# A fused two-layer kernel on one core: 28 of the 32 results are stored from GpSimd's queue instead of ScalarE's

## The chip, the core and the metric

The kernel runs on one core of one Trainium2 chip. The metric is the device time of one execution in microseconds (us). A core has five engines with an instruction stream of their own: TensorE (PE in the profile, its weight loads PEld), VectorE (DVE), ScalarE (ACT), GpSimd (POOL) and SyncE (SP). They meet in semaphores: one instruction adds to a semaphore, and another waits until it has reached a number. A DMA is started by an instruction on an engine's stream and adds 16 to its semaphore when the data have landed. SBUF is the on-chip memory of 128 partitions, PSUM the 8 accumulation banks.

## The reference

```python
x = x + _L0_cond_ref(x, itok_B_0_7, L0_cond_W, L0_cond_Wr, L0_cond_A, L0_cond_B)
x = x + _L1_cond_ref(x, itok_B_0_15, L1_cond_weight)

def _L1_cond_ref(x, adapter_ids, weight):
    w = weight[adapter_ids]
    return jnp.einsum('bsi,boi->bso', x, w)
```

x is 8 rows (sequences) of 256 tokens by 1024 features in float32. The first layer is a dense 1024 by 1024 product with a routed low-rank addition. The second layer, which this change is about, picks one 1024 by 1024 matrix of 16 for each row and adds x times its transpose to x. The kernel gets the "x +" by adding the identity to the matrix.

## The kernel before

The first layer takes the first 217 us, and the change leaves it alone. The second layer (W1 in the code) follows on TensorE without a gap. Its work is cut like this:

- A **result** o (0 to 31) is a block of 128 tokens by 512 output features of one row of x. There are 4 results a row: two halves of the features (a **group** of W1, g = o // 2), and in each half two blocks of tokens (t). A result is 24 matmuls: 8 blocks of the contraction by 3 products of high and low parts (lines 1419 to 1421). The operands are split into high and low so that the product keeps float32's precision. Result 31 is done in two pieces of 256 columns.
- A **tile** n (0 to 63) is 128 rows of output features of W1, 8 for each row of x, 4 for each group. A tile goes through a chain of five steps on five engines: SP loads it in 4 DMAs (line 429) into one of 5 raw slots (the slot of tile n - 5 must be free, that is transposed); GpSimd adds the ones of the identity's 128 by 128 block (`add_ones`, line 512); VectorE transposes it (`turn_w1`, line 759); ScalarE copies the high part (`high_w1`, line 1106); VectorE subtracts to get the low part (`low_w1`, line 765). TensorE can begin the two results of a group when the last of its 4 tiles has its low part (`w1_ready`).
- Once a row, ScalarE and VectorE also split x itself (`x1_high` line 1097, `x1_low` line 749), and ScalarE starts the load of a later row's x from where the first layer kept it (`load_x1`, lines 1080 and 1084).

The order on each engine is written out by hand, and each engine keeps it. On VectorE it is turn n, low n - 1, turn n + 1, low n, and so on, with `x1_low` behind low n - 1 where n is 18, 26, ... On ScalarE each result o has two `high_w1` (tiles 10 + 2o and 11 + 2o), then `put_out(o)`: wait until TensorE is done with the result, copy its PSUM bank into one of 4 places of `sums13`, wait for that copy, start the store (lines 1123 and 1127). On GpSimd the stage holds nothing but the 64 `add_ones`, in order, each waiting only for its load.

Where the stage is tight is fixed by two orders. Since low 12 + 2o needs high 12 + 2o, and that stands behind `put_out(o)` on ScalarE, tile 14 + 2o can't be transposed before the copy of result o. And the buffers of the split W1 are 3 groups.

Of the kernel before, what the change touches and what calls it, by code (L numbers as in the profile page):

```python
# [5 lines left out]
def cond_resid_kernel(nc, x, lang_ids, adapter_ids, w0, wr, a, b, w1, out):  # L6
# [7 lines left out]
    NB, T, D = x.shape  # L14
    E, R, _ = a.shape
    NA = w1.shape[0]
    P = 128
    Q = 4
    S = P // Q
    DQ = D // Q  # L20
    M = D // P
# [3 lines left out]
    TT = T // P  # L25
# [33 lines left out]
    def x_item(s, h, t):  # L59
        return ("x", s, h, t)  # L60

    GROUPS = 3
    NW1 = NB * M
    L1_OUTS = NB * 2 * TT
    OUTS = 4
# [60 lines left out]
    out_rows = out.rearrange("n t d -> (n t) d")  # L126
# [6 lines left out]
    with ctx:  # L133
        def sb(name, shape, dt=F32):
            return ctx.enter_context(nc.sbuf_tensor(name, shape, dt))

        def sem(name):
            return ctx.enter_context(nc.semaphore(name))
# [15 lines left out]
        sums13 = sb("sums13", [P, HM, HALF])  # L154
# [38 lines left out]
        def quarter_w(i, r, of=turned_wf):  # L193
            return of[:, r + (HM if i in (4, 5) else 0), (HALF if i in (3, 4) else 0):][:, 0:HALF]
# [21 lines left out]
        def half_x(h, t, last):  # L216
            return tokens_f[:, h * XT + t, last * HALF:(last + 1) * HALF]
# [20 lines left out]
        def sides(p):  # L238

            kind = p[0]  # L240
            if kind in ("xl", "xr"):
                t, h = p[1], kind == "xr"
                cut, ms = slice(t * P, (t + 1) * P), slice(h * HM, (h + 1) * HM)
                return (half_x(0, t, h).rearrange("p (m f) -> p m f", m=HM), early_hi[:, ms, cut], early_lo[:, ms, cut])
            if kind in ("wl", "wr"):
                i, r = (1, p[1]) if kind == "wl" else (2, p[1])
                return turned_wf[:, r, (i - 1) * HALF:i * HALF], u_whole(i, 0)[:, r], u_whole(i, 1)[:, r]
            if kind == "b":
                return b_whole, bT_hi, bT_lo
            if kind == "bd":  # L250
                return bd_sum, bd_hi[:], bd_lo[:]
            if kind == "u":
                _, i, r = p
                return s2_sum(r) if i == 6 else quarter_w(i, r), u_part(i, r, 0), u_part(i, r, 1)
            _, s, i, k = p
            if (s, i) == (0, 6):
                return t2_early[:, :, k * P:(k + 1) * P], t2_by_tile(k, 0), t2_by_tile(k, 1)
            if i in (1, 2):
                return quarter_x(0, (HM if i == 2 else 0) + k), unit(s, i, k, 0), unit(s, i, k, 1)
            src = unit(s, i, k, 1, ring_f) if i == 6 else own_place(i, k, tokens_f)  # L260
            return src, x_part(s, i, k, 0), x_part(s, i, k, 1)
# [91 lines left out]
        l1_ready = sem("l1_ready")  # L353
        l1_copied = sem("l1_copied")
        stored = [sem(f"stored{s}") for s in range(OUTS)]

        def quarter_at(s, quarter, r):
            return 16 * s + HM * QUARTERS.index(quarter) + r
# [4 lines left out]
        def featured_at(s, h, t):  # L363
            return GT * s + XT * h + t
# [48 lines left out]
        def raw_tile(slot):  # L413
            return raw[:, slot] if slot < RAW else ring_f[:, 2 * (slot - RAW):2 * (slot - RAW) + 2]\
                .rearrange("p s f -> p (s f)")

        def result_parts(o):
            parts = 2 if o == L1_OUTS - 1 else 1
            return [slice(n * HALF // parts, (n + 1) * HALF // parts) for n in range(parts)]

        def l1_bank(o):
            return banks[:, (o + 4) % 8, :]
# [75 lines left out]
        @block.gpsimd  # L498
        def _(pool):
            nc.gpsimd.memset(wr_raw, 0.0).then_inc(wr_zeroed, 1)  # L500
            nc.gpsimd.memset(ident[:], 0.0).then_inc(consts, 1)
            nc.gpsimd.iota(iota_i[:], [[1, E]], base=0, channel_multiplier=0).then_inc(consts, 1)
            pool.wait_ge(consts, 1)
            nc.gpsimd.affine_select(out=ident[:], in_=ident[:], compare_op=ALU.not_equal, fill=1.0, base=0,
                                    pattern=[[-1, P]], channel_multiplier=1).then_inc(consts, 1)
            pool.wait_ge(consts, 3)
            nc.gpsimd.tensor_copy(iota_f[:], iota_i[:]).then_inc(setup, 1)
            def add_ones(item):
                m = item[1] % M
                spot = raw_tile(SLOT[item]).rearrange("p (q j) -> p q j", q=Q)[:, :, m * S:(m + 1) * S]  # L510
                pool.wait_ge(raw_loaded[SLOT[item]], FILLS[item] * (Q * 16))
                nc.gpsimd.tensor_tensor(spot, spot, ident[:].rearrange("p (q j) -> p q j", q=Q), ALU.add)\  # L512
                    .then_inc(ones_added, 1)

            def make_t1(t):
                pool.wait_ge(transposed, TURN_AT[x_item(0, 1, t)] + 1)
                pool.wait_ge(featured, featured_at(0, 0, t) + 1)
                if t == 0:
                    pool.wait_ge(lo_done, LOW_AT["wr", 0] + 1)
                else:  # L520
                    pool.wait_ge(t2_done, t)
                nc.gpsimd.tensor_tensor(half_x(0, t, 0), half_x(1, t, 0), half_x(0, t, 0), ALU.subtract)\
                    .then_inc(t1_done, 1)

            def make_s3(r):
                pool.wait_ge(transposed, TURN_AT["w", HM + r] + 1)
                pool.wait_ge(lo_done, LOW_AT["wl", r] + 1)
                if r == 0:
                    pool.wait_ge(t2_done, XT)
                else:  # L530
                    pool.wait_ge(s2_done, r)
                a11, a21 = quarter_w(7, r), quarter_w(5, r)
                nc.gpsimd.tensor_tensor(a11, a11, a21, ALU.subtract).then_inc(s3_done, 1)

            def low(p):
                pool.wait_ge(hi_done, PIECE_AT[p] + 1)
                src, high_part, low_part = sides(p)
                nc.gpsimd.tensor_tensor(low_part, src, high_part.bitcast(F32), ALU.subtract).then_inc(pool_lo_done, 1)

            low(("xl", 1))
            low(("xl", 2))
            pool.wait_ge(diagonal, 3)
            low(("wr", 1))
            pool.wait_ge(lo_done, LOW_AT["wl", 3] + 1)
            low(("wr", 2))
            pool.wait_ge(lo_done, LOW_AT["xr", 1] + 1)
            low(("wr", 3))
            pool.wait_ge(lang_loaded, 16)  # L550
            nc.gpsimd.tensor_copy(lang_f[:], lang_i[:]).then_inc(setup, 1)
            for t in range(XT):
                make_t1(t)
            for r in range(HM - 1):
                make_s3(r)

            for n in range(NW1):
                add_ones(("w1", n))

        @block.vector  # L560
        def _(dve):
# [388 lines left out]
        def _(act):  # L950
# [156 lines left out]
                    .then_inc(w1_hi_done, 1)  # L1107

            def put_out(o):
                row, half, t = o // (2 * TT), o // TT % 2, o % TT  # L1110
                s = o % OUTS
                act.wait_ge(l1_ready, o + 1)
                if o < OUTS:
                    act.wait_ge(summed_up, added_at(1, "22", HM - 1) + 1)
                else:
                    act.wait_ge(stored[s], o // OUTS * 16)
                dst = out_rows[row * T + t * P:row * T + (t + 1) * P, :]\
                    .rearrange("p (q h f) -> h p q f", q=Q, h=2)[half]
                parts = len(result_parts(o))
                for n in range(parts):  # L1120
                    ks, fs = slice(n * HM // parts, (n + 1) * HM // parts), slice(n * P // parts, (n + 1) * P // parts)
                    act.wait_ge(l1_ready, o + n + 1)
                    nc.scalar.activation(sums13[:, s].rearrange("p (q k s) -> p q k s", q=Q, k=HM)[:, :, ks],
                                         l1_bank(o + n).rearrange("p (k q s) -> p q k s", q=Q, k=HM)[:, :, ks],
                                         ACT.Copy).then_inc(l1_copied, 1)
                    act.wait_ge(l1_copied, o + n + 1)
                    act.dma_start(dst[:, :, fs], sums13[:, s].rearrange("p (q f) -> p q f", q=Q)[:, :, fs])\
                        .then_inc(stored[s], 16)

            for t in range(XT):  # L1130
                high(("xl", t))
# [97 lines left out]
            for o in range(L1_OUTS):  # L1229
# [4 lines left out]
                row, last = o // (2 * TT), o % (2 * TT)  # L1234
# [4 lines left out]
                elif last == 2 * TT - 1 and row + 2 < NB:  # L1239
                    x1_high(row + 2)  # L1240
            for s in range(OUTS):
                act.wait_ge(stored[s], sum(len(result_parts(o)) for o in range(s, L1_OUTS, OUTS)) * 16)

        @block.tensor
        def _(pe):
# [203 lines left out]
```

## Time and profile before

| | us |
|---|---|
| three runs, median (lowest to highest) | 396.9 (396.72 to 397.14) |
| the profiled execution, its own time | 396.9 |
| its span from the first to the last instruction | 395.1 |
| TensorE busy in it | 389.8 (99%) |
| VectorE busy | 307.9 (78%) |
| ScalarE busy | 173.8 (44%) |
| GpSimd busy | 60.7 (15%) |

[...] The 1.8 us between span and time lie outside the first and the last instruction. Shares over the whole span mix two layers, so the rows below are taken from the second layer, 217 to 395 us, wherever possible.

### The profile page before, as it was taken

To read this page: it belongs to the slowest core of one execution; us is meant where nothing else is said; L and a number is where in the kernel's file an instruction comes from. 1 tells how busy PE (TensorE), PEld (TensorE's weight loads), DVE (VectorE), ACT (ScalarE), POOL (GpSimd) and SP (SyncE) were. 2 spreads that over 40 slices of the span, in tenths; PEclk is the share of its full clock that TensorE was granted. 3 is DMA by queue.
4 is the path that set the end of the run, shared out by engine and by line. 5 is a ranking of instruction groups with operands and counts; after the bars stand their busy time and mean duration, and the time that the engine had idled before them with its cause. 6 is when DMAs were issued, how large, how long until landed. Compare 5 with 4: busy or idle time off the path is not lost.

```text
span 395.1 us, 5948 instructions
## 1 busy us (share of the span) xinstructions
PE 389.8 (99%) x1888; PEld 329.9 (83%) x1888; DVE 307.9 (78%) x415; ACT 173.8 (44%) x245; POOL 60.7 (15%) x86
## 2 busy tenths in 40 slices
PE   8999999999999999999999999999999999999996
PEld 8888988888889888888888888888888888888886
DVE  3899998988554757048877967999999999999600
ACT  3362283554400243254275334555665656556411
POOL 3134300000000000000110211332321231312000
PEclk9999999999999999999999999999999999999999
DMA  7999750113776100009492999999999999897212
GB/s 202 226 224 216 109 147 2 53 55 107 234 217 165 25 1 0 2 1 247 130 330 71 274 265 273 274 253 278 259 280 291 286 267 302 256 268 166 80 53 55
DMA packets 88129, 68.60 MB, mean 174 GB/s; under 512 B 16386, under 2 KB 87074, under 8 KB 87586
## 3 DMA queue, kind: packets, MB, share of 16 engines
q1 hardware_dynamic: 61472, 46.59, 49.2%
q10 hardware_dynamic: 26626, 21.64, 17.9%
q8 instruction: 15, 0.25, 0.3%
q14 instruction: 16, 0.13, 0.1%
HBM read 53.51 MB, written 14.68 MB: 173 GB/s over the span
## 4 chain that ended last, share of the span: by engine, by line
PE 97%; DMA 1%; SPq 1%; issue 0%; DVE 0%; ACT 0%
PE banks L1421 15%; PE banks L1419 15%; PE banks L1420 15%; PE banks L1282 13%; PE banks L1284 13%; PE banks L1283 13%; PE banks L1275 6%; PE banks L1260 2%; PE banks L1296 2%; PE banks L1293 2%; PE banks L1295 2%; DMA sums<-in_L_cond_Wr_dram 1%; PE banks L1314 0%; SPq L436 0%; SPq L483 0%; SPq L429 0%
## 5 line engine op out<-in xcount | busy, mean ns | idle before, releaser
L1282 PE MATMUL banks<-ring,weights 128*128 128x512 f32 x192 | 75.2, 392 | 0.0
L1420 PE MATMUL banks<-weights,tokens 128*128 128x512 f32 (+1 forms) x184 | 69.9, 380 | 0.0
L1421 PE MATMUL banks<-weights,tokens 128*128 128x512 f32 (+1 forms) x184 | 69.9, 380 | 0.0
L1419 PE MATMUL banks<-weights,tokens 128*128 128x512 f32 (+1 forms) x184 | 69.9, 380 | 0.0
L1106 ACT ACTIVATE weights<-weights_f 128x1024 fp32r<-128x1024 f32 x44 | 46.6, 1061 | 50.1 <-DVE weights_f L759 49.3
L512 POOL TENSOR_TENSOR raw<-raw,ident 128x128 f32<-128x128 f32 x42 | 30.0, 714 | 219.2 <-DMA raw<-in_L_cond_weight_dram 219.1
L759 DVE STREAM_TRANSPOSE weights_f<-raw 128x1024 f32<-128x1024 f32 x42 | 51.7, 1232 | 8.2 <-POOL raw L512 7.7
L765 DVE TENSOR_TENSOR weights<-weights_f,weights 128x1024 fp32r<-128x1024 f32 x44 | 52.7, 1198 | 0.7 <-ACT weights L1106 0.6
L1284 PE MATMUL banks<-ring,turned_w 128*128 128x512 f32 x128 | 49.8, 389 | 0.0
L1283 PE MATMUL banks<-tokens,weights 128*128 128x512 f32 x128 | 49.8, 389 | 0.0
L1282 PEld LDWEIGHTS banks<-ring,weights 128*128 128x128 f32 x192 | 36.0, 188 | 7.6 <-issue 0.3
L1420 PEld LDWEIGHTS banks<-weights,tokens 128*128 128x128 f32 x184 | 34.6, 188 | 6.6
L1419 PEld LDWEIGHTS banks<-weights,tokens 128*128 128x128 f32 x184 | 34.6, 188 | 6.5
L1421 PEld LDWEIGHTS banks<-weights,tokens 128*128 128x128 f32 x184 | 34.6, 188 | 6.5
L1005 ACT ACTIVATE ring<-tokens_f 128x512 fp32r<-128x512 f32 x40 | 22.5, 621 | 28.0 <-PE banks L1284 23.6
L1106 ACT ACTIVATE turned_w<-weights_f 128x1024 fp32r<-128x1024 f32 x20 | 21.2, 1061 | 23.3 <-DVE weights_f L759 23.2
L1419 PE MATMUL banks<-turned_w,tokens 128*128 128x512 f32 x80 | 31.1, 389 | 0.0
L1420 PE MATMUL banks<-turned_w,tokens 128*128 128x512 f32 x80 | 31.1, 389 | 0.0
L1421 PE MATMUL banks<-turned_w,tokens 128*128 128x512 f32 x80 | 31.1, 389 | 0.0
L1284 PEld LDWEIGHTS banks<-ring,turned_w 128*128 128x128 f32 x128 | 24.0, 188 | 5.0
L1283 PEld LDWEIGHTS banks<-tokens,weights 128*128 128x128 f32 x128 | 24.0, 188 | 5.0
L759 DVE STREAM_TRANSPOSE weights_f<-ring_f 128x1024 f32<-128x1024 f32 x22 | 27.0, 1228 | 0.0
(131 smaller groups left out, 626.0 us busy)
## 6 DMA issues: line engine op xcount, KB each, us to landing
raw<-in_L_cond_weight_dram SPq DMA_DIRECT2D x168, 128.0 KB, 5.2
ring_f<-in_L_cond_weight_dram SPq DMA_DIRECT2D x88, 128.0 KB, 5.5
out_dram<-sums ACTq DMA_DIRECT2D x31, 256.0 KB, 5.6
raw<-in_x_dram SPq DMA_DIRECT2D x48, 128.0 KB, 3.3
x_kept<-stage ACTq DMA_DIRECT2D x24, 256.0 KB, 3.1
raw<-in_L_cond_W_dram SPq DMA_DIRECT2D x16, 128.0 KB, 3.4
turned_w_f<-in_x_dram SPq DMA_DIRECT2D x12, 128.0 KB, 3.4
ring_f<-in_L_cond_W_dram SPq DMA_DIRECT2D x12, 128.0 KB, 3.6
```

Of the source, the lines that this page charges most:

```text
L512: nc.gpsimd.tensor_tensor(spot, spot, ident[:].rearrange("p (q j) -> p q j", q=Q), ALU.add)\
L759: nc.vector.transpose(w1_turn(n).rearrange("p (m q s) -> p q m s", m=M, q=Q), raw_tile(SLOT[item]).rearrange("p (q m j) -> p q m j", q=Q, ...
L765: nc.vector.tensor_tensor(w1_dest(n, 1), w1_turn(n).rearrange("p (m f) -> p m f", m=M), w1_dest(n, 0).bitcast(F32), ALU.subtract).then_inc ...
L1005: nc.scalar.activation(sides(p)[1], sides(p)[0], ACT.Copy).then_inc(hi_done, 1)
L1106: nc.scalar.activation(w1_dest(n, 0), w1_turn(n).rearrange("p (m f) -> p m f", m=M), ACT.Copy)\
L1275: mm = nc.tensor.matmul(ps, xT[:, m, :], fac[:, m, 0:FC], start=m == 0, stop=m == M - 1)
L1282: nc.tensor.matmul(ps, u_hi, x_hi, start=first and k == 0, stop=False, skip_group_check=True)
L1283: nc.tensor.matmul(ps, u_hi, x_lo, start=False, stop=False, skip_group_check=True)
L1284: nc.tensor.matmul(ps, u_lo, x_hi, start=False, stop=k == HM - 1, skip_group_check=True)\
L1419: nc.tensor.matmul(ps, x_hi, w_hi, start=m == 0, stop=False)
L1420: nc.tensor.matmul(ps, x_hi, w_lo, start=False, stop=False)
L1421: mm = nc.tensor.matmul(ps, x_lo, w_hi, start=False, stop=m == M - 1)
```

## The change

The store of results 0 to 27 is no longer started by ScalarE behind its copy but by GpSimd. ScalarE's `put_out` keeps the copy. The last four results (five DMAs, since result 31 is in two pieces) stay as they were, with a semaphore of their own. On GpSimd the stores are put into the list of `add_ones`: the first 12 tiles, then for each result o the tiles 12 + 2o and 13 + 2o, then a wait for the copy of result o, then its store.

```diff
@@ -353,6 +353,7 @@
         stored = [sem(f"stored{s}") for s in range(OUTS)]
+        stored_last = sem("stored_last")
@@ -417,6 +418,10 @@
+
+        def out_place(o):
+            row, half, t = o // (2 * TT), o // TT % 2, o % TT
+            return out_rows[row * T + t * P:row * T + (t + 1) * P, :].rearrange("p (q h f) -> h p q f", q=Q, h=2)[half]
@@ -554,8 +559,17 @@
-            for n in range(NW1):
+
+            for n in range(M + 4):
                 add_ones(("w1", n))
+            for o in range(L1_OUTS):
+                for n in range(M + 4 + 2 * o, M + 6 + 2 * o):
+                    if n < NW1:
+                        add_ones(("w1", n))
+                if o < L1_OUTS - OUTS:
+                    pool.wait_ge(l1_copied, o + 1)
+                    pool.dma_start(out_place(o), sums13[:, o % OUTS].rearrange("p (q f) -> p q f", q=Q))\
+                        .then_inc(stored[o % OUTS], 16)
@@ -1123,9 +1134,10 @@
-                    act.wait_ge(l1_copied, o + n + 1)
-                    act.dma_start(dst[:, :, fs], sums13[:, s].rearrange("p (q f) -> p q f", q=Q)[:, :, fs])\
-                        .then_inc(stored[s], 16)
+                    if o >= L1_OUTS - OUTS:
+                        act.wait_ge(l1_copied, o + n + 1)
+                        act.dma_start(out_place(o)[:, :, fs], sums13[:, s].rearrange("p (q f) -> p q f", q=Q)[:, :, fs])\
+                            .then_inc(stored_last, 16)
@@ -1239,7 +1251,8 @@
             for s in range(OUTS):
-                act.wait_ge(stored[s], sum(len(result_parts(o)) for o in range(s, L1_OUTS, OUTS)) * 16)
+                act.wait_ge(stored[s], (L1_OUTS // OUTS - 1) * 16)
+            act.wait_ge(stored_last, sum(len(result_parts(o)) for o in range(L1_OUTS - OUTS, L1_OUTS)) * 16)
```

GpSimd's stream in the second layer before, at tiles 19 to 24 (raw and ring_f are the raw slots, with the semaphore of each slot's load behind):

```order
L512 TENSOR_TENSOR ring_f<-ring_f,ident 128x4x32 [waits raw_loaded3]
L512 TENSOR_TENSOR ring_f<-ring_f,ident 128x4x32 [waits raw_loaded4]
L512 TENSOR_TENSOR raw<-raw,ident 128x4x32 [waits raw_loaded0]
L512 TENSOR_TENSOR raw<-raw,ident 128x4x32 [waits raw_loaded1]
L512 TENSOR_TENSOR raw<-raw,ident 128x4x32 [waits raw_loaded2]
L512 TENSOR_TENSOR ring_f<-ring_f,ident 128x4x32 [waits raw_loaded3]
```

The same place in the changed kernel, tile 19 and then stores 3, 4 and 5 with the tiles 20 to 23 between them:

```order
L517 TENSOR_TENSOR ring_f<-ring_f,ident 128x4x32 [waits raw_loaded3]
L571 DMA out_dram<-sums 512x1x128 [waits l1_copied]
L517 TENSOR_TENSOR ring_f<-ring_f,ident 128x4x32 [waits raw_loaded4]
L517 TENSOR_TENSOR raw<-raw,ident 128x4x32 [waits raw_loaded0]
L571 DMA out_dram<-sums 512x1x128 [waits l1_copied]
L517 TENSOR_TENSOR raw<-raw,ident 128x4x32 [waits raw_loaded1]
L517 TENSOR_TENSOR raw<-raw,ident 128x4x32 [waits raw_loaded2]
L571 DMA out_dram<-sums 512x1x128 [waits l1_copied]
```

An `add_ones` that waited only for its load now also stands behind a store, and that store waits for ScalarE's copy. A store writes 512 separate stretches of 128 floats.

ScalarE's stream before, from the copy of result 4 to the store of result 6 (L1106 is `high_w1`, L1084 a load of x):

```order
L1123 ACTIVATE sums<-banks 128x512 [waits l1_ready,stored0]
L1127 DMA out_dram<-sums 512x1x128 [waits l1_copied]
L1084 DMA lora_g_f<-x_kept 128x1024 [waits kept2,kept1,kept3,kept0,x1_ready]
L1106 ACTIVATE turned_w<-weights_f 128x8x128 [waits l1_ready,transposed] x2
L1123 ACTIVATE sums<-banks 128x512 [waits l1_ready,stored1]
L1127 DMA out_dram<-sums 512x1x128 [waits l1_copied]
L1106 ACTIVATE turned_w<-weights_f 128x8x128 [waits l1_ready,transposed] x2
L1123 ACTIVATE sums<-banks 128x512 [waits l1_ready,stored2]
L1127 DMA out_dram<-sums 512x1x128 [waits l1_copied]
```

The same place in the changed kernel:

```order
L1134 ACTIVATE sums<-banks 128x512 [waits l1_ready,stored0]
L1098 DMA lora_g_f<-x_kept 128x1024 [waits kept2,kept1,kept3,kept0,x1_ready]
L1120 ACTIVATE turned_w<-weights_f 128x8x128 [waits l1_ready,transposed] x2
L1134 ACTIVATE sums<-banks 128x512 [waits l1_ready,stored1]
L1120 ACTIVATE turned_w<-weights_f 128x8x128 [waits l1_ready,transposed] x2
L1134 ACTIVATE sums<-banks 128x512 [waits l1_ready,stored2]
```

The store and the wait for the copy are gone from ScalarE, and nothing else has moved on it. TensorE's, VectorE's and SP's streams hold the same instructions in the same order.

## Rows read from the trace of the kernel before

**Rows 1.** The page, part 1: busy us (share of span) and instructions
```profile
PE 389.8 (99%) x1888; PEld 329.9 (83%) x1888; DVE 307.9 (78%) x415; ACT 173.8 (44%) x245; POOL 60.7 (15%) x86
```

**Rows 2.** The page, part 4: the chain that ended last, by engine
```profile
PE 97%; DMA 1%; SPq 1%; issue 0%; DVE 0%; ACT 0%
```

**Rows 3.** The waits of PE: us in total, times, longest
```profile
PE banks L1248 <- POOL ident L504: 1.7, 1, 1.7
PE banks L1260 <- DVE fac L775: 0.4, 1, 0.4
```

**Rows 4.** A stretch of the second layer: busy us by engine, clock, DMA share
```profile
core 0: us, PE busy (x) PEld busy (x) DVE busy (x) ACT busy (x) POOL busy (x), PEclk, DMA share, GB/s
255.00:275.00 20.00, 20.00 (x90) 16.57 (x89) 20.00 (x18) 12.33 (x14) 5.96 (x7) 1.00 1.03 258
```

**Rows 5.** PE in order of time: first matmul of results 8 and 31
```profile
260.88 0.39 PE L1419 MATMUL banks<-weights,tokens 128*128 128x512 f32 x1
...
386.00 0.28 PE L1419 MATMUL banks<-weights,tokens 128*128 128x256 f32 x1
```

**Rows 6.** DVE in order of time, turn 18, x1_low, turns 19 and 20, low 19
```profile
249.73 1.25 DVE L759 STREAM_TRANSPOSE weights_f<-raw 128x1024 f32<-128x1024 f32 x1 [0.36 <-POOL raw L512]
...
252.00 2.62 DVE L749 TENSOR_TENSOR tokens<-lora_g_f,tokens 128x1024 fp32r<-128x1024 f32 x2
254.54 1.23 DVE L759 STREAM_TRANSPOSE weights_f<-ring_f 128x1024 f32<-128x1024 f32 x1
...
256.81 1.23 DVE L759 STREAM_TRANSPOSE weights_f<-ring_f 128x1024 f32<-128x1024 f32 x1
257.97 1.18 DVE L765 TENSOR_TENSOR weights<-weights_f,weights 128x1024 fp32r<-128x1024 f32 x1
```

**Rows 7.** Line 765, low_w1: ns min/median/max, first and last start
```profile
L765 DVE TENSOR_TENSOR weights<-weights_f,weights x44: 1170/1177/1482, 181.5 to 370.5; 128x1024 fp32r<-128x1024 f32 x44
```

**Rows 8.** POOL in order of time: tiles 17, 18, 19 and 25
```profile
246.00 0.99 POOL L512 TENSOR_TENSOR raw<-raw,ident 128x128 f32<-128x128 f32 x1 [1.71 <-DMA raw<-in_L_cond_weight_dram]
248.21 1.49 POOL L512 TENSOR_TENSOR raw<-raw,ident 128x128 f32<-128x128 f32 x1 [1.22 <-DMA raw<-in_L_cond_weight_dram]
250.46 0.47 POOL L512 TENSOR_TENSOR ring_f<-ring_f,ident 128x128 f32<-128x128 f32 x1 [0.76 <-DMA ring_f<-in_L_cond_weight_dram]
...
266.34 0.46 POOL L512 TENSOR_TENSOR ring_f<-ring_f,ident 128x128 f32<-128x128 f32 x1 [4.61 <-DMA ring_f<-in_L_cond_weight_dram]
```

**Rows 9.** The page, part 5: add_ones, count, busy us, mean ns
```profile
L512 POOL TENSOR_TENSOR raw<-raw,ident 128x128 f32<-128x128 f32 x42 | 30.0, 714 | 219.2 <-DMA raw<-in_L_cond_weight_dram 219.1
```

**Rows 10.** ACT in order of time around results 4 and 6
```profile
256.78 0.58 ACT L1123 ACTIVATE sums<-banks 128x512 f32<-128x512 f32 x1
257.38 0.55 ACTq L1127 DMA_DIRECT2D out_dram<-sums  x1
...
258.71 1.06 ACT L1106 ACTIVATE turned_w<-weights_f 128x1024 fp32r<-128x1024 f32 x1 [1.36 <-DVE weights_f L759]
...
265.82 0.58 ACT L1123 ACTIVATE sums<-banks 128x512 f32<-128x512 f32 x1
```

**Rows 11.** DVE in order of time: transpose of tile 26
```profile
270.38 1.23 DVE L759 STREAM_TRANSPOSE weights_f<-raw 128x1024 f32<-128x1024 f32 x1
```

**Rows 12.** The page, part 3 and 6: queues; store and W1 load, us to landing
```profile
q1 hardware_dynamic: 61472, 46.59, 49.2%
q10 hardware_dynamic: 26626, 21.64, 17.9%
...
raw<-in_L_cond_weight_dram SPq DMA_DIRECT2D x168, 128.0 KB, 5.2
...
out_dram<-sums ACTq DMA_DIRECT2D x31, 256.0 KB, 5.6
```

**Rows 13.** Line 1127, all stores: us from issue to landing
```profile
DMA to landing us min/median/max: 2.3/5.3/9.9
```

**Rows 14.** ACT in order of time: the end of the span
```profile
392.37 0.54 ACTq L1127 DMA_DIRECT2D out_dram<-sums  x1
```

More of the change, by code:

```diff
@@ L1109, in put_out @@
             def put_out(o):
-                row, half, t = o // (2 * TT), o // TT % 2, o % TT
                 s = o % OUTS
@@ L1116, in put_out @@
                     act.wait_ge(stored[s], o // OUTS * 16)
-                dst = out_rows[row * T + t * P:row * T + (t + 1) * P, :]\
-                    .rearrange("p (q h f) -> h p q f", q=Q, h=2)[half]
                 parts = len(result_parts(o))
```

## The prediction

> **What bounds the kernel now.** I read the busy shares, the chain that ended last, TensorE's waits, and then the second layer engine by engine. The page says that TensorE is busy for 389.8 of 395.1 us [rows 1], and the chain is 97% TensorE with nothing of ScalarE or GpSimd in it [rows 2]. Busy matmuls overlap, so the waits decide: TensorE waits twice in the whole program, 1.7 and 0.4 us, both at the start [rows 3]. In the second layer it never waits. Results 8 and 31 begin at 260.88 and 386.00 us [rows 5], so a result takes (386.00 - 260.88) / 23 = 5.44 us, and result o begins at 386.00 - 5.44 x (31 - o): result 28 at 369.68, result 30 at 380.56.
>
> The second limit is near. VectorE is busy for 20.00 of 20.00 us [rows 4]. A tile costs it 256.81 - 254.54 = 2.27 us (a transpose and a subtraction), and each row of x 2.62 more [rows 6], so the 8 tiles and the x of a row cost 8 x 2.27 + 2.62 = 20.8 us against 4 x 5.44 = 21.8 on TensorE. It is behind at first and slowly catches up. What counts is by how much a group of W1 is ready before TensorE needs it. Group 4 is ready when tile 19's low part is done: 257.97 + 1.18 = 259.15 [rows 6], and result 8 begins at 260.88, so the slack is **1.73 us**. Group 15 is ready at 370.5 + 1.18 = 371.7 [rows 7], result 30 begins at 380.56: slack **8.9 us**. A change that delays the tiles by less than these costs nothing.
>
> **The change part by part.**
>
> *Removed from ScalarE:* 28 times an issue of 0.55 us [rows 10] and the wait for its own copy. ScalarE is busy for 12.3 of 20 us in the second layer [rows 4] and is not in the chain; its copies free PSUM banks for results 8 further on (38 us), while the copy of result 4, whose matmuls end when result 5 begins, at 244.56, starts at 256.78 [rows 10], 12 us late with no wait on TensorE. Value: 0. Without that cover it would be worth at most 28 x 0.6 = 17 us, which no row supports.
>
> *Added to GpSimd:* 28 stores. No DMA starts from GpSimd in the kernel before: its queues are SP's and ScalarE's, both of the hardware kind [rows 12]. So the time T that a store holds GpSimd has no row. Below, ScalarE spends 0.55 us on the same store [rows 10]; zero or a gain is excluded, since an instruction is added to a stream. Above, if GpSimd had to stay with the transfer until it landed, T would be 5.6 us [rows 12] (median of all 5.3 [rows 13]). I take 2.0, nearer to the issue than to the landing, because in the rows a queue engine is released long before its transfer lands; software making 512 stretches should cost some multiple of 0.55.
>
> [...]
>
> *What T does there.* GpSimd now has per result one store and two add_ones, of 0.46 us alone and 0.714 on average [rows 8, 9]: 2.0 + 1.43 = 3.4 of 5.44 us. So it keeps up. Two thresholds lie above. First, VectorE starts to wait: store 6 can go after tile 25's add at 266.34 + 0.46 = 266.80 [rows 8] (copy 6 ends at 266.40 [rows 10]), and tile 26 has to be added by its transpose at 270.38 [rows 11]: T up to 270.38 - 266.80 - 0.46 = **3.1 us** goes unseen. At store 2 it is less. That store now stands behind tile 17's add, ending at 246.99, and tile 18's transpose began at 249.73 [rows 6, 8]; with the add behind it this leaves 249.73 - 246.99 - 0.46 = 2.3 us for T, or 1.3 if the add again takes 1.49. At T = 2.0 the delay of VectorE is thus 0 to 0.7 us, inside the slack of 1.73. Second, TensorE waits. In continuous running store 3 begins at 250.93, after tile 19's add [rows 8]; from there to tile 63's add are 22 stores and 44 adds, 22 x (T + 1.43); then transpose, high and low part, 1.23 + 1.06 + 1.18 = 3.5 [rows 6, 10]. Group 15 would be ready at 250.9 + 22T + 31.5 + 3.5, which passes 380.56 from **T = 4.3 us** on. At 2.0 the cost is 0.
>
> *Moved transfers.* The same 28 x 256 KB go from ScalarE's queue to a third one, which is 7.2 of that queue's 21.6 MB [rows 12]. The 16 DMA engines are already occupied (share 1.03 [rows 4]), so the stores share with W1's loads as before, only no longer in line behind the 512 to 1,024 KB loads of x on ScalarE's queue. The bytes due by the end of such a load are the same, so a W1 load isn't later than the load and the store were together; what it can lose in between is at most one store's 256 KB, 256 / 258 = 1.0 us at the 258 GB/s of [rows 4], less than 1.73. A place of sums13 is needed again 4 results (22 us) later, and a store lands in 5.6 [rows 12], so results 4 to 31 find it free, and so does the last copy.
>
> *The end.* The last five stores stay on ScalarE: last issue at 392.37 [rows 14], landing 2.3 us on [rows 13]. Nothing there changes.
>
> **Sum.** 0 (ScalarE) + 0 (GpSimd at T = 2.0) + 0 (transfers) + 0 (end) on the profiled execution's own 396.9 us, which is also the median of the three runs. **396.9 us.** A difference of 0.2% (0.8 us) is about what a measurement of this kernel can tell from no change.
>
> **The rivals.**
>
> *GpSimd becomes the bound (slower).* Place: store, two adds, store. Price: 22T - 94.7 us from T = 4.3 on, by the sum above (250.9 + 35.0 - 380.56 = -94.7); at T = 5.0 it is 15 us (412), at 5.6 it is 28 us (425). For it: 512 stretches in software, and the adds beside a busy VectorE show that GpSimd may have to wait for that engine, 1.49 instead of 0.47 us [rows 8]. Against: it takes 8 times ScalarE's issue. Chance 0.16.
>
> [...]
>
> *VectorE is slowed (slower).* Making descriptors may take from VectorE what an add takes: low_w1 is 1.482 us at most against 1.177 [rows 7], so 0.31 for each instruction hit. From group 4 to group 15 there are 22 stores and 8.9 us of slack, so it decides from 8.9 / 22 = 0.40 us for each store. One hit a store costs nothing; two cost 22 x 0.62 - 8.9 = 4.7 us (401.6); four cost 18 us (415). Chance 0.11.
>
> *The queue has no room (slower).* GpSimd can't put a store into its queue before the last one has landed. With landing at 5.3 us [rows 13] and T of 2.0 a store would come every 7.3 us, adds inside: 250.9 + 22 x 7.3 + 3.5 - 380.56 = 34 us (431). For it: stores come every 5.44 us and land in 5.6, so the queue is nearly always in use. Against: ScalarE's queue shows no such wait, issuing at 0.55 us behind loads of x four times as large. Chance 0.07.
>
> [...]
>
> *Early tiles late.* The two small delays at groups 4 and 5 (0.7 of order, 1.0 of sharing) meet: 1.7 against 1.73, so up to 1 us of wait if contention is worse, 397.9. Chance 0.05.
>
> *Faster.* ScalarE's freed time pulls VectorE's tiles forward, and TensorE turns out to have gained somewhere. The waits of TensorE [rows 3] leave no place; only the 1.8 us outside the span or the final landing could move. 395.9; chance 0.03.
>
> **How the numbers follow.** No change 0.58, the four slower cases 0.39, faster 0.03. Likeliest 396.9, with its own range 396.4 to 397.7. The range of all: its low end is that of no change, 396.3. Above, leaving out all of the queue-room case (0.07), a T above some 4.9 (0.06) and the dearest third of VectorE's case (0.03) brings the end to 250.9 + 22 x 4.9 + 35.0 - 380.56 + 396.9, about 410. Outside remain 0.16 above and 0.03 below. Faster 0.03, same 0.58, slower 0.39.
>
> **What would show it.** Right: TensorE's waits stay at two, results begin every 5.44 us, GpSimd shows a third queue with 28 stores, busy or held for under 3.1 us each, and adds end before the transposes wait for them; ScalarE loses 28 issues with its copies at the same times; VectorE's low_w1 median stays at 1.177. Wrong by GpSimd: VectorE waits for GpSimd in line 759, then TensorE for line 765, first at result 8 or 12 and then at every group. Wrong by VectorE: the median of lines 759 and 765 rises and VectorE has no idle time. Wrong by room: GpSimd's stores are spaced by the landing time. The prediction fails if T exceeds 4.3 us, or VectorE loses over 0.4 us a store.

## The result: slower by 2.2%

The changed kernel takes **405.65 us** in the median (404.57 to 406.5, 5 runs), the kernel before 396.9 (396.72 to 397.14). The ratio is 1.0217, 95% interval 1.0202 to 1.0231, so 8.7 us were lost. The time lies inside the stated range, but the forecast was no change, and that was wrong. The profiled execution took 406.11 us with a span of 404.3, 9.2 more than before. In this document a median and its range hold every execution of a kernel, and a ratio leaves out those that took over 1.5% longer than the kernel's fastest.

The page of the changed kernel: its busy shares, the DMA queues, and the chain that ended last:

```profile
PE 392.1 (97%) x1888; PEld 329.8 (82%) x1888; DVE 310.2 (77%) x415; ACT 173.0 (43%) x245; POOL 77.6 (19%) x114
...
q1 hardware_dynamic: 61472, 46.59, 49.6%
q10 hardware_dynamic: 11842, 14.29, 11.3%
q0 software_dynamic: 2240, 7.34, 5.8%
...
PE 85%; issue 5%; SPq 4%; DVE 2%; POOL 2%; DMA 1%; ACT 1%; ACTq 0%
```

Against [rows 1, 2] TensorE is no longer the whole chain: GpSimd appears in it and VectorE has a share of 2%, and 5% is "issue", an engine idle for no reason that the profile can show. A third queue, of the software kind, carries 7.34 MB, the 28 stores.

TensorE's waits, to be held against the two of [rows 3]:

```profile
PE banks L1432 <- issue: 5.5, 3, 1.9
PE banks L1261 <- POOL ident L509: 1.7, 1, 1.7
PE banks L1432 <- DVE turned_w L779: 0.9, 1, 0.9
PE banks L1295 <- DVE weights L626: 0.6, 1, 0.6
```

And GpSimd's store line (ns min/median/max; what its engine sat idle for, in us and times; us from issue to landing):

```profile
L571 POOL DMA_DIRECT2D out_dram<-sums x28: 713/729/839, 235.5 to 389.4; - x28
its engine sat idle before it (us, times) until:
  issue: 64.4, 17
  ACT sums L1134: 28.8, 10
...
DMA to landing us min/median/max: 2.7/4.6/8.0
```

The four new waits of TensorE at line 1432, the first matmul of a result, are those at results 8, 10, 12 and 24. The store itself is short, 0.73 us. But in front of 17 of the 28 stores GpSimd sat for 64.4 us altogether with nothing to wait for that the profile knows. The next rows show what it sat for. GpSimd in order of time, stores 3 and 4 (line 571) and the add_ones between them:

```profile
259.10 0.73 POOL L571 DMA_DIRECT2D out_dram<-sums  x1 [5.83 <-issue]
259.78 0.55 POOL L517 TENSOR_TENSOR ring_f<-ring_f,ident 128x128 f32<-128x128 f32 x1
260.20 0.54 POOL L517 TENSOR_TENSOR raw<-raw,ident 128x128 f32<-128x128 f32 x1
265.30 0.73 POOL L571 DMA_DIRECT2D out_dram<-sums  x1 [4.57 <-issue]
```

The DMA view of the stretch of each of these two (us from issue to landing at the end):

```profile
out_dram<-sums POOLq DMA_DIRECT2D x1, 256.0 KB, 5.9
out_dram<-sums POOLq DMA_DIRECT2D x1, 256.0 KB, 5.6
```

Store 3 starts at 259.10 and lands 5.9 us later, at 265.0; store 4 starts at 265.30 and lands at 270.9; store 5 starts at 271.20. Worked out in this way for all 28, 18 stores start about 0.3 us after the landing of the one before, and not one starts before it. The other nine that had a store before them came later than that because their copy was not there yet: each starts 0.40 us behind the end of its copy. The view above counts 17 and not 18, since it books the 2.9 us before store 2 to the copy, although that copy had ended 5.5 us earlier and store 2 too starts 0.3 us behind the landing of store 1.

How this reaches TensorE shows in VectorE's timeline in the changed kernel, with the transposes of tiles 18 and 20 and the low part of 19:

```profile
252.89 1.25 DVE L773 STREAM_TRANSPOSE weights_f<-raw 128x1024 f32<-128x1024 f32 x1 [1.80 <-POOL raw L517]
...
260.36 1.25 DVE L773 STREAM_TRANSPOSE weights_f<-ring_f 128x1024 f32<-128x1024 f32 x1 [0.59 <-POOL ring_f L517]
261.53 1.18 DVE L779 TENSOR_TENSOR weights<-weights_f,weights 128x1024 fp32r<-128x1024 f32 x1
```

TensorE's timeline has the last matmul of result 7 and the first of result 8:

```profile
260.58 0.39 PE L1434 MATMUL banks<-weights,tokens 128*128 128x512 f32 x1
262.81 0.47 PE L1432 MATMUL banks<-weights,tokens 128*128 128x512 f32 x1 [1.85 <-issue]
```

Tile 18 is transposed at 252.89 instead of 249.73 [rows 6], since its add stood behind store 2, which stood until store 1 had landed. Tile 20's add stood behind store 3 in the same way, and VectorE takes tile 19's low part only behind the transpose of tile 20. So tile 19's low part ends at 261.53 + 1.18 = 262.71 instead of 259.15, and result 8 starts at 262.81 instead of 260.88 [rows 5].

The waits are not all. Two stretches of the changed kernel, columns as in [rows 4]:

```profile
255.00:275.00 20.00, 17.27 (x76) 13.67 (x75) 16.54 (x16) 8.04 (x10) 4.90 (x9) 1.00 0.97 240
275.00:295.00 20.00, 18.06 (x72) 14.41 (x73) 19.64 (x17) 10.99 (x13) 8.02 (x12) 0.91 0.87 232
```

And two matmuls of result 12 from TensorE's timeline:

```profile
290.13 0.63 PE L1433 MATMUL banks<-weights,tokens 128*128 128x512 f32 x1
290.56 0.63 PE L1434 MATMUL banks<-weights,tokens 128*128 128x512 f32 x1
```

From 289.2 to 292.6 matmuls follow each other at 0.43 us instead of 0.227: the granted clock was 0.50, with 1.00 on both sides of it and in the same stretch of the kernel before. It fell about a microsecond after TensorE's wait in front of result 12. Result 12 takes 7.18 us instead of 5.44, so the low clock costs 1.7 us. By the starts of the results the 9.2 us are made up so: 1.9 at result 8, 1.2 at 10, 2.2 at 12, 3.6 from there to 24 (the low clock and a wait of 1.9), 0.3 from 24 to the end.

### The profile page after: what moved, and what is told of

The parts are those of the page before. It is cut to its first block, busy times and chain, and to the rows that moved or that the text cites. A ratio compares the mean times of both kernels' runs of the same rounds, so it can differ in the third digit from the quotient of the medians.

```text
span 404.3 us, 5948 instructions
## 1 busy us (share of the span) xinstructions
PE 392.1 (97%) x1888; PEld 329.8 (82%) x1888; DVE 310.2 (77%) x415; ACT 173.0 (43%) x245; POOL 77.6 (19%) x114
## 3 DMA queue, kind: packets, MB, share of 16 engines
q10 hardware_dynamic: 11842, 14.29, 11.3%
q0 software_dynamic: 2240, 7.34, 5.8%
## 4 chain that ended last, share of the span: by engine, by line
PE 85%; issue 5%; SPq 4%; DVE 2%; POOL 2%; DMA 1%; ACT 1%; ACTq 0%
PE banks L1432 13%; PE banks L1434 13%; PE banks L1433 13%; PE banks L1295 12%; PE banks L1297 12%; PE banks L1296 12%; PE banks L1288 6%; SPq L434 2%; PE banks L1309 2%; PE banks L1306 2%; PE banks L1308 2%; SPq L441 1%; DMA turned_w_f<-in_x_dram 1%; DVE weights L626 1%; POOL out_dram L571 1%
## 5 line engine op out<-in xcount | busy, mean ns | idle before, releaser
L1432 PE MATMUL banks<-weights,tokens 128*128 128x512 f32 (+1 forms) x184 | 70.8, 385 | 5.5 <-issue 5.5
L1434 PE MATMUL banks<-weights,tokens 128*128 128x512 f32 (+1 forms) x184 | 70.6, 384 | 0.0
L1433 PE MATMUL banks<-weights,tokens 128*128 128x512 f32 (+1 forms) x184 | 70.5, 383 | 0.0
L517 POOL TENSOR_TENSOR raw<-raw,ident 128x128 f32<-128x128 f32 x42 | 28.6, 692 | 164.6 <-DMA raw<-in_L_cond_weight_dram 164.5
L779 DVE TENSOR_TENSOR weights<-weights_f,weights 128x1024 fp32r<-128x1024 f32 x44 | 53.7, 1221 | 0.6 <-ACT weights L1120 0.5
L1432 PEld LDWEIGHTS banks<-weights,tokens 128*128 128x128 f32 x184 | 35.0, 190 | 13.3 <-issue 6.7
L1433 PEld LDWEIGHTS banks<-weights,tokens 128*128 128x128 f32 x184 | 35.0, 190 | 6.7
L1434 PEld LDWEIGHTS banks<-weights,tokens 128*128 128x128 f32 x184 | 34.9, 190 | 6.7
L571 POOL DMA_DIRECT2D out_dram<-sums x28 | 20.5, 732 | 93.2 <-issue 64.4
```

Source lines behind the costliest of these rows:

```text
L571: pool.dma_start(out_place(o), sums13[:, o % OUTS].rearrange("p (q f) -> p q f", q=Q))\
L779: nc.vector.tensor_tensor(w1_dest(n, 1), w1_turn(n).rearrange("p (m f) -> p m f", m=M), w1_dest(n, 0).bitcast(F32), ALU.subtract).then_inc ...
L1432: nc.tensor.matmul(ps, x_hi, w_hi, start=m == 0, stop=False)
L1433: nc.tensor.matmul(ps, x_hi, w_lo, start=False, stop=False)
L1434: mm = nc.tensor.matmul(ps, x_lo, w_hi, start=False, stop=m == M - 1)
```

## The experiments

Three theories stood at the start. **Room**: GpSimd's queue has room for one such store, and the next has to stay until it has landed. **Software work**: making 512 stretches next to a busy VectorE takes GpSimd 2 to 6.5 us. **One at a time**: GpSimd never has two DMAs under way. And a fourth, **order**, that tiles behind a wait for a copy are late by themselves. Ratios are to the kernel before, in the same job.

### More room for descriptors

```diff
-    nc = _bacc.Bacc("TRN2", ..., dynamic_dma_scratch_size=1024)
+    nc = _bacc.Bacc("TRN2", ..., dynamic_dma_scratch_size=2048)
-        top_i = sb("top_i", [P, GT, 8], U32)
+        top_i = in_stage([P, GT, 8], U32)
...
```

> The changed kernel with 2,048 instead of 1,024 bytes a partition set aside for GpSimd's DMA descriptors; twelve small tables of the first layer (640 bytes) are moved into a free part of another buffer to make the room, and nothing else. Theory of room (a store is held until the one before has landed, because two don't fit): with twice the room no store is held; every store holds GpSimd for 1.1 us as the unhindered ones do in the changed kernel (1.13), TensorE never waits in the second layer, 397 us (396.6 to 397.6). Theory of software work (making 512 stretches beside a busy VectorE takes 2 to 6.5 us): nothing changes, 405.6 us with TensorE waiting 4 times. Theory of one at a time (GpSimd never has two DMAs under way, whatever the room): nothing changes, 405.6 us.

Measured: 397.28 us (396.58 to 398.33, 10 runs), ratio 1.0004 (0.9994 to 1.0013). The store line:

```profile
L584 POOL DMA_DIRECT2D out_dram<-sums x28: 712/724/829, 235.9 to 376.7; - x28
its engine sat idle before it (us, times) until:
  ACT sums L1147: 36.5, 19
  issue: 0.3, 1
...
DMA to landing us min/median/max: 2.7/6.2/7.9
```

The 64.4 us before 17 stores have become 0.3 before one, with the same 512 stretches and the same 0.72 us. By the DMA view store 2 starts 3.8 us before store 1 has landed. So the room is the cause: 1,024 bytes hold the stores, 2,048 don't; software work and one at a time are out. The stores don't land sooner for it, rather later (6.2 us against 4.6). Two are now often under way at once, which may be the reason, but no run here separates that. TensorE still waits once in the profiled execution, 1.2 us at result 8: the early slack is nearly used up even so. The twelve moved tables are no cause of the gain: the last experiment has them moved too and is slow again.

### The waits without the stores

```diff
                     pool.wait_ge(l1_copied, o + 1)
-                    pool.dma_start(out_place(o), ...).then_inc(stored[o % OUTS], 16)
```

> GpSimd waits for the copy of each result at the same place between the tiles as in the changed kernel, but issues no store; ScalarE stores all results as in the kernel before. Theory of room and theory of software work both: the order by itself costs nothing, 396.9 us (396.5 to 397.4). Theory of order (tiles queued behind the wait for a copy are late by themselves): a part or all of the 8.7 us is here, 399 to 405 us.

Measured: 396.84 us (396.5 to 398.93), ratio 1.0001 (0.9987 to 1.0016). The order costs nothing by itself.

### Every second result

```diff
-                if o < L1_OUTS - OUTS:
+                if o < L1_OUTS - OUTS and o % 2 == 0:
```

> GpSimd stores only the even results up to 26 (14 stores), ScalarE the odd ones and the last four. Theory of room: stores on GpSimd come every 10.9 us, longer than any landing seen (2.7 to 8.0 us), so none is held, each takes 1.1 us, 397 us (396.6 to 397.6). Theory of software work: a store still holds GpSimd for 2 to 6.5 us (median about 4), but at one in two results GpSimd keeps up, 397 to 399 us; the theories differ in the time held, 1.1 against 4 us.

Measured: 396.81 us (396.13 to 398.57), ratio 0.9998 (0.9985 to 1.0011). GpSimd's 14 stores take 0.73 us each and were held for 0.3 us in all. Twice the distance is as good as twice the room, 396.81 us against 397.28.

### Fewer and longer stretches

```diff
-                    pool.dma_start(out_place(o), sums13[:, o % OUTS].rearrange("p (q f) -> p q f", q=Q))\
+                    pool.dma_start(out_rows[..., half * HALF:(half + 1) * HALF], sums13[:, o % OUTS])\
```

> The changed kernel, but GpSimd's stores write each partition's 512 floats as one stretch of 2,048 bytes instead of four of 512 (the results of 0 to 27 have their columns in another order, so the output is not the reference's); bytes are the same, stretches 128 instead of 512 a store. Theory of room: a quarter of the descriptors, several stores fit, none is held, at most 1.1 us each, 397 us (396.6 to 397.6). Theory of software work: a quarter of the work, 1 to 2 us each, also about 397 us. Theory of one at a time: a store is still held until the one before has landed, 403 to 406 us.

The output of this kernel has its columns in another order than the reference's. Measured: 396.98 us (396.41 to 398.47), ratio 1.0006 (0.9994 to 1.0019). The same bytes in 128 stretches need no more than the 1,024 bytes of room: 0.4 us of holding in all, although these stores land later still:

```profile
L572 POOL DMA_DIRECT2D out_dram<-sums x28: 539/557/695, 233.1 to 375.3; - x28
...
DMA to landing us min/median/max: 2.3/6.9/9.2
```

What fills the queue here is the number of stretches, not the bytes: 28 stores of 256 KB are held for 64.4 us in 512 stretches and for 0.4 in 128. The time that a store takes on GpSimd doesn't follow the stretches in proportion: over all runs its median is 0.73 us for 512, 0.78 for 384, 0.73 for 256, and 0.54 to 0.56 for 128.

### Three quarters of a store

```diff
-                    pool.dma_start(out_place(o), ...)\
+                    pool.dma_start(out_place(o)[:, 0:3], ...)\
...
+                        act.dma_start(out_place(o)[:, 3:4], ...)\
+                            .then_inc(quarter_stored[s], 16)
```

> GpSimd stores three of the four column blocks of results 0 to 27 (384 stretches), ScalarE the fourth (128 stretches) right behind its copy; same bytes, room of 1,024 bytes. [...] Theory of one at a time: held as in the changed kernel until the one before has landed, 402 to 406 us.

Measured: 397.17 us (396.7 to 398.05), ratio 1.0008 (0.9998 to 1.0018), 0.3 us of holding in all. With 384 stretches two stores are under way together in the small room: one starts at 262.03, and the one before, started at 257.25, lands at 264.6. So one at a time is out at this setting too, and the theory of room, which asks only that two such stores fit, holds.

### Stores in halves and in quarters

```diff
-                    pool.dma_start(out_place(o), sums13[:, o % OUTS].rearrange("p (q f) -> p q f", q=Q))\
-                        .then_inc(stored[o % OUTS], 16)
+                    for part in range(2):
+                        qs = slice(2 * part, 2 * part + 2)
+                        pool.dma_start(out_place(o)[:, qs], ...[:, qs]).then_inc(stored[o % OUTS], 16)
```

> The changed kernel with each of GpSimd's 28 stores cut into two DMAs of 256 stretches (two of the four column blocks each); same bytes, same room of 1,024 bytes. The runs before showed that a store is held only where the one before hasn't landed and the room is 1,024 bytes. [...] Hold times shrink, 397 to 401 us. Theory of one at a time at this setting (whatever the size, one DMA until it has landed): each half waits for the half before, the holds are at least as long as in the changed kernel and there are twice as many, 410 us or more.

Measured: 403.92 us (400.82 to 405.95, 4 runs), ratio 1.0194 (1.0146 to 1.0243): between the two ranges, above the first one's 401. In the profiled execution, the fastest of the four, 18 halves were held, 45.0 us in all. It is always the second half of a result that is held, and it starts about 0.3 us after the **second** half of the store before has landed. The range of 397 to 401 rested on the author's estimate that the landing of the first half would be enough; no run shows that, and it was too kind. Around result 2 the two halves of result 1 land at 249.3 and 250.6, the first half of result 2 goes off at 247.26 and the second at 250.99. So three halves are under way at once, where the next expectation says two at most.

The quarters (four DMAs of 128 stretches) were to tell how the room is counted. A place stands for one stretch of each of the core's 16 DMA engines, so that a quarter has 128 / 16 = 8, and each DMA adds some more; this way of counting is the author's estimate.

> The changed kernel, room of 1,024 bytes, each of GpSimd's 28 stores cut into four DMAs of 128 stretches (one column block each); same bytes. With halves, a half began once the second DMA before it had landed, so two were under way at most; whole stores one at most; three-quarter stores two. A limit of two DMAs under way, whatever their size, would hold the third quarter of every result for most of a landing (4 to 5 us) and so does worse than the halves: 408 us or more. Room counted in descriptors with few extra ones for each DMA (8 places and 1) has five or more quarters under way, with little or no hold: 397 to 400 us. Room counted with many extra places for each DMA (8 and 8, which also fits the runs so far) has four under way: the quarters of a result go off together and the next result's first waits for the landing of the four before, near 400 to 405 us.

Measured: 400.51 us (397.74 to 404.93, 8 runs), ratio 1.0091 (1.0056 to 1.0126). The profiled execution is the slowest, 404.93 us, which the ratio leaves out. GpSimd's timeline around result 2 (line 573 the quarters, line 517 add_ones):

```profile
244.94 1.62 POOL L573 DMA_DIRECT2D out_dram<-sums  x3
250.01 0.54 POOL L573 DMA_DIRECT2D out_dram<-sums  x1 [3.44 <-issue]
250.56 0.47 POOL L517 TENSOR_TENSOR raw<-raw,ident 128x128 f32<-128x128 f32 x1
```

Three quarters of result 2 go off while all four of result 1 are still under way, so up to seven DMAs are: no limit of two, and no eight extra places for each, since seven quarters would then take 7 x 16 = 112 and two whole stores, which are never under way together, only 2 x 40 = 80. The fourth is held until 250.01, and the last quarter of result 1 had landed at 249.7. The same holds for result 3 and others (start 256.16, landing 255.8). A count of 8 places and 1 for each quarter fits the starts (7 x 9 = 63 places were there, and 2 x 33 = 66 for two whole stores were not) but not the end of the hold: by it the fourth could have gone at 247.8, when the first quarter of result 1 landed. So none of the three ways of counting that I had named gives the whole; it looks as if room came back in lumps of one result's 512 stretches. That with 1,024 bytes a whole store starts only when the whole one before has landed is shown, by all 27 starts of the changed kernel; the rule behind it stays open.

### The late start

```diff
-                if o < L1_OUTS - OUTS:
+                if 8 <= o < L1_OUTS - OUTS:
```

> ScalarE stores results 0 to 7 and the last four, GpSimd 8 to 27, room of 1,024 bytes. In the changed kernel TensorE waits at results 8, 10, 12 (2.0, 1.1 and 2.1 us, behind which the clock halves for some us) and 24 (1.9 us). Theory that the holds cost only where the tiles have little slack (1.7 us at result 8, growing later): the three early waits and the low clock are gone, at most the one at result 24 stays, 397 to 399 us, although stores on GpSimd are held as before from result 9 on. Theory that GpSimd's mean rate is the bound (holds of 4 us plus 1.4 us of adds against 5.44): 20 of 28 stores are left, so 5 us or more of the 8.7 stay, 401 to 404 us.

Measured: 399.14 us in the median, but the ten times spread from 396.52 to 406.72; the ratio, 1.0035 (1.0006 to 1.0064), is over the seven up to 400.7 and so too kind: the median of all ten is 0.6% above the kernel before. The profiled execution is the fastest one. In it GpSimd is held before 13 stores for 40.1 us and TensorE doesn't wait at all in the second layer. So in that execution the holds cost nothing where the tiles are ahead, as the theory of slack had it; the times of the others suggest that this is at the edge. Neither expectation's range holds the whole, and which results TensorE waits at in the longer executions was not seen.

### The stores further back

```diff
-            for n in range(M + 4):
+            for n in range(M + 6):
                 add_ones(("w1", n))
             for o in range(L1_OUTS):
-                for n in range(M + 4 + 2 * o, M + 6 + 2 * o):
+                for n in range(M + 6 + 2 * o, M + 8 + 2 * o):
```

> The changed kernel with every store on GpSimd two tiles further back in its list (store o behind tile 15 + 2o instead of 13 + 2o), room of 1,024 bytes. Theory that what costs is the tiles queued behind a held store: each store may be held for about 4.5 to 5.4 us more before a tile is late, so no wait of TensorE, 397 to 398 us, though the holds themselves are as long as before. Theory of rate: the stores still come at the landing time of the one before (about 6 us against 5.44), lateness adds up to the end, 400 to 404 us.

Measured: 404.62 us (404.12 to 405.66, 4 runs), ratio 1.0191 (1.0174 to 1.0208). My theory, that two more tiles ahead of each store would cover the holds, fell, and the time is a little above the 400 to 404 of the theory of rate. The store line:

```profile
its engine sat idle before it (us, times) until:
  issue: 75.1, 22
  ACT sums L1134: 20.2, 5
```

TensorE's waits:

```profile
PE banks L1432 <- issue: 4.2, 5, 1.2
...
PE banks L1432 <- DVE weights L779: 1.7, 1, 1.7
...
PE banks L1432 <- DVE turned_w L779: 0.6, 1, 0.6
```

From store 2 (257.86) to store 23 (375.51) a store comes every 5.60 us, each 0.3 us behind the landing of the one before, where TensorE needs 5.44. GpSimd's list moves on by two tiles per landing, which is slower than TensorE takes them, and the waits come back, at seven results here. The mean rate is not the whole, though: 21 x 0.16 us would be 3.4 us, and the loss is 7.7. The landings are uneven as well, 3.6 to 7.8 us between stores 2 and 22, which may make up the rest; that is not shown.

### Room, but the wait put back by hand

```diff
                     pool.wait_ge(l1_copied, o + 1)
+                    if o:
+                        pool.wait_ge(stored[(o - 1) % OUTS], ((o - 1) // OUTS + 1) * 16)
                     pool.dma_start(out_place(o), ...)
```

> The kernel with 2,048 bytes for descriptors (397.3 us), plus one wait: before each store GpSimd waits until the store of the result before has landed. It puts back by hand what the theory of room says that the small room does. If that theory names the whole cause, the time is that of the changed kernel, 404.5 to 406.5 us, with TensorE waiting at results 8, 10 and 12. If the small room costs in another way too (slower descriptors, or transfers that land later), it stays below 402 us.

Measured: 407.19 us (405.12 to 413.02, 4 runs), ratio 1.0237 (1.0209 to 1.0265). GpSimd's idle time before the stores, now with a name:

```profile
its engine sat idle before it (us, times) until:
  DMA out_dram<-sums: 70.3, 19
  ACT sums L1149: 21.9, 7
```

TensorE's waits:

```profile
PE banks L1447 <- issue: 4.9, 4, 2.6
PE banks L1447 <- DVE weights L794: 2.6, 1, 2.6
```

70.3 us before 19 stores for the landing of a store, against 64.4 before 17 with no name in the changed kernel. The time is 0.7 us above the range that was expected of it, but the interval overlaps that of the changed kernel (1.0202 to 1.0231). TensorE waits five times, at results 8, 16, 18, 20 and 24, of which only the first was expected. The wait by hand is also a little dearer than what it copies: a held store starts 0.66 us behind the landing of the one before and not 0.31. With that said, a wait for the landing is enough to explain the whole loss, and nothing here points to slower descriptors or transfers beside it.

## Why the prediction was wrong

*What bounds the kernel*: right. TensorE's 5.44 us a result, the slack of 1.73 us at result 8 and VectorE as the near second limit are what decided. The first wait came at result 8, as the last part of the prediction said it would if GpSimd was late; it did not then come at every group, but at results 10, 12 and 24.

*ScalarE's freed time is worth 0*: right. With the stores held away (more room, every second result) the time is that of before, within 0.2%.

*The time T that a store holds GpSimd*: this is the step that failed. T = 2.0 was taken "because in the rows a queue engine is released long before its transfer lands". That holds for the work of a store, which is even smaller, 0.73 us, or 1.13 from the copy it waited for. No run shows the 2.0 as a cost of its own. And the reason doesn't hold for the time that a store keeps GpSimd, which had a mean of 3.4 us over stores 3 to 24 and up to 6.6. The upper bound, GpSimd staying until the transfer lands (5.6 us), had nearly the right mechanism, except that a store waits for the landing of the store before and not for its own.

*The two thresholds*: the first was useful. Store 2 left 2.3 us before VectorE would wait; it was held for 3.7, and VectorE was late there. The second, 22T - 94.7 with T = 4.3, was not: at a mean of 3.4 us it promises no loss. So a better T would not have been enough. The sum looked only at the last group and at one T for all, while the holds are already long at stores 2 to 5 (3.7, 6.6, 5.3 and 5.0 us), where the slack is smallest. Later ones are as long (6.2 us at store 18), and TensorE's only later wait is at result 24. With ScalarE storing the first eight results the early waits were gone in the profiled execution.

*Moved transfers*: W1's loads did not suffer; those into the `raw` slots land in 4.1 us in the median where it was 5.2, those into `ring_f` in 4.8 where it was 5.5.

*The rivals.* The queue without room was the right mechanism, with a chance of 0.07, and its price of 34 us was four times too high: it added a T of 2.0 to a landing of 5.3 for 7.3 us a store. Starts were in fact one landing and 0.3 us apart, 5.60 where all were held. What spoke for it, stores every 5.44 us that land in 5.6, weighed more than I let it; what I set against it, ScalarE's queue issuing at 0.55 us behind loads four times as large, is evidence on a hardware queue alone. The sign that it named, stores spaced by the landing time, is what the trace shows. That two such stores don't fit into the 1,024 bytes is shown by the runs alone; no row of before could tell it.

Early tiles late (chance 0.05) is what is left with the room doubled: 1.2 us of wait at result 8 in the profiled execution, against up to 1 us in the prediction, while the median of that kernel is 397.28 us.

GpSimd as the bound by software work, and VectorE slowed, did not happen: low_w1 has a mean of 1.221 us against 1.198, which is 0.05 us a store and not 0.40. A busy VectorE did not hold the stores up either: with more room, it is busy for 20.00 of 20 us from 255 to 275, about half of it with fp32 transposes and the rest with `tensor_tensor`, and the four stores there still take 0.72 to 0.73 us.

*The end*: right: the last store is issued at 401.56 us, and with the 2.3 us of its landing that makes 403.9 against a span of 404.3.

A slip besides: the prediction gives the low end of no change once as 396.4 and once as 396.3; nothing hangs on it.

## What to carry to other kernels

GpSimd's queue had a size here: with 1,024 bytes set aside, no store of 512 stretches started before the one before had landed, and with 2,048 they did. Before moving DMAs to GpSimd, set the time between them against their landing time in the trace (here 5.44 against 5.6 us), and test whether two fit in the room set aside; if not, everything in GpSimd's list advances at one landing a store, as it did here every 5.60 us with the stores further back. Here each of these was enough: twice the room, every second store or a quarter of each store on another queue, or fewer and longer stretches (tried only with the output's columns in another order, so no cure for this kernel as it is). None of them beat the kernel before, because the engine that was relieved had no one waiting for it.

A mean rate isn't enough where the slack is uneven: hold each wait against the slack at its own place, the early ones first. And idle time that the profile books as "issue" in front of a DMA on GpSimd can be the mark of a full queue, as the 64.4 us before 17 stores were here: compare the DMA's start with the landing of the one before.

## What was not expected of the hardware

A store of 256 KB is 80 packets on GpSimd's queue (2,240 / 28) and 528 on ScalarE's ((26,626 - 11,842) / 28), with the same 512 stretches. By their sizes in the trace, GpSimd's 80 are 64 of 4,096 bytes and 16 of 4 bytes, ScalarE's 528 are 512 of 512 bytes and 16 of 4. In 128 stretches it is 80 on GpSimd's queue as well, and there the stores are held for 0.4 us instead of 64.4, so it isn't the number of packets that fills the queue either. In quiet, at the end of the stage, both land alike: 2.7 us from GpSimd and 2.6 from ScalarE.

TensorE's granted clock fell to 0.50 for 3.4 us at result 12, after starts that were late by 2.0, 1.1 and 2.1 us at results 8, 10 and 12, and brought 1.7 us of slow matmuls on top of these. The mean clock is 0.994 to 0.996 in four of the five executions and 1.000 in the fastest. Several waits are not needed for it: in the kernel with the wait put back by hand the clock fell to 0.50 for 3.4 us at result 8, behind one wait of 2.6 us. And they don't always bring it: with the quarters, waits of 0.8, 2.0, 2.3 and 1.8 us left the clock at 1.00 until the last result was done.
